# A selective-scan, attention and expert kernel: decay and scan of a tile in two halves of 512 columns

## The edit

In images 1 to 3 the decay and the scan of a tile are each made in two instructions of 512 columns, one PSUM bank each; the second half of the scan starts from the last state of the first. The first half of a decay waits only for the first half of the scan before it. VectorE's order becomes: first half of tile 0, input product, second half of tile 0, both halves of tile 1, first half of tile 2, output product, second half of tile 2, input product. The decay semaphore now counts halves. Image 0 keeps its instructions.

```diff
--- before.py
+++ after.py
@@ -149,6 +149,7 @@
         qk_copy = sem("query_key_product_copied")
         qk_store = sem("query_key_product_stored")
         da_done = sem("da_done")
+        scan_half = sem("scan_first_half_done")
         scan_done = sem("scan_done")
         hc_done = sem("hc_done")
         acc_done = sem("acc_done")
@@ -218,6 +219,7 @@
                 230, 232, 234, 236, 238, 239, 241, 245, 250, 250, 250, 250)
         E_B = NE * NH
         PAIRS_B = E_B * PAIRS
+        FIRST_TILES = K * N * CT
 
         block = ctx.enter_context(nc.Block())
 
@@ -324,6 +326,13 @@
                         m = k * N + DT_N + j
                         at[next(c for c in range(pieces(m, 0)[0], PACE[-1]) if c % PIECES == 0 and c not in at)] = (k, j)
             return at
+
+        def scan_half_at(k, i):
+
+            return half_at(1 - i if k % 2 else i)
+
+        def half_at(s):
+            return slice(s * HALF, (s + 1) * HALF)
 
         def rev(ap, k):
             return ap[:, ::-1] if k % 2 else ap
@@ -604,9 +613,18 @@
 
                     act.wait_ge(dt_read, dt_use(kk, j, NH - 1) + 1)
 
-                act.wait_ge(scan_done, (kk * N + n) * CT + (CT + j))
-                act.activation(banks(DA, 2), dt[:, k % 2, j, :], ACT.Exp,
-                               scale=nega[:, j, n + k * N:n + k * N + 1]).then_inc(da_done, 1)
+                t, rate = (kk * N + n) * CT + j, nega[:, j, n + k * N:n + k * N + 1]
+                if is_int(b, 0):
+                    act.wait_ge(scan_done, CT + t)
+                    act.activation(banks(DA, 2), dt[:, k % 2, j, :], ACT.Exp, scale=rate).then_inc(da_done, 2)
+                    return
+                if t == FIRST_TILES:
+                    act.wait_ge(scan_done, CT + t)
+                else:
+                    act.wait_ge(scan_half, t - FIRST_TILES)
+                act.activation(banks(DA), dt[:, k % 2, j, scan_half_at(k, 0)], ACT.Exp, scale=rate).then_inc(da_done, 1)
+                act.wait_ge(scan_done, CT + t)
+                act.activation(banks(DA + 1), dt[:, k % 2, j, scan_half_at(k, 1)], ACT.Exp, scale=rate).then_inc(da_done, 1)
 
             def fold(t):
 
@@ -924,14 +942,30 @@
                 if j == 0:
 
                     dve.wait_ge(row_free, b_use(kk, n, len(columns(b)) - 1) + 2)
-                dve.wait_ge(da_done, t + 1)
+                dve.wait_ge(da_done, 2 * t + (2 if is_int(b, 0) else 1))
 
                 if is_int(b, 0) and j < SUM_PE:
                     dve.wait_ge(acc_pe, (k * N + n) * SUM_PE + (j + 1))
                 else:
                     dve.wait_ge(acc_done, t + 1)
-                dve.tensor_tensor_scan(rev(h[:, j, :], k), rev(banks(DA, 2), k), rev(dbu[:, n % 2, j, :], k),
-                                       0.0, ALU.mult, ALU.add).then_inc(scan_done, 1)
+                if is_int(b, 0):
+                    dve.tensor_tensor_scan(rev(h[:, j, :], k), rev(banks(DA, 2), k), rev(dbu[:, n % 2, j, :], k),
+                                           0.0, ALU.mult, ALU.add).then_inc(scan_done, 1)
+                else:
+                    part = scan_half_at(k, 0)
+                    dve.tensor_tensor_scan(rev(h[:, j, part], k), rev(banks(DA), k), rev(dbu[:, n % 2, j, part], k),
+                                           0.0, ALU.mult, ALU.add).then_inc(scan_half, 1)
+
+            def scan_rest(b, k, n, j):
+
+                if is_int(b, 0):
+                    return
+                t = ((b * K + k) * N + n) * CT + j
+                part, edge = scan_half_at(k, 1), HALF if k % 2 else HALF - 1
+                dve.wait_ge(da_done, 2 * t + 2)
+                dve.wait_ge(scan_half, t - FIRST_TILES + 1)
+                dve.tensor_tensor_scan(rev(h[:, j, part], k), rev(banks(DA + 1), k), rev(dbu[:, n % 2, j, part], k),
+                                       h[:, j, edge:edge + 1], ALU.mult, ALU.add).then_inc(scan_done, 1)
 
             def outputs(b, k, n):
 
@@ -964,9 +998,11 @@
                 side(0)
                 if not last:
                     inputs(b, k, n + 1, 0)
+                scan_rest(b, k, n, 0)
                 scan(b, k, n, 1)
                 if after and last:
                     step_input(*after, 1)
+                scan_rest(b, k, n, 1)
                 if after and n == DT_N:
                     split_rest(*after)
                 side(1)
@@ -977,8 +1013,9 @@
                     split_half(*after, new_rows)
                 elif first and not last:
                     inputs(b, k, n + 1, 1)
+                scan(b, k, n, 2)
                 outputs(b, k, n)
-                scan(b, k, n, 2)
+                scan_rest(b, k, n, 2)
                 if new_rows is not None and not first:
                     split_half(*after, new_rows)
                 if not last:
```

## What the kernel has to compute

```python
def step(h, inp):                        # one position of the sequence
    dtt, ut, bt, ct = inp
    dA = jnp.exp(dtt[..., None] * A)     # the decay
    h = h * dA + (dtt * ut)[..., None] * bt[:, :, None, :]
    y = jnp.einsum('bkdn,bkn->bkd', h, ct)
    return (h, y)
_, ys = jax.lax.scan(step, h0, (dt_l, u_l, B_l, C_l))
...
t = t + attention(ln(t))
t = t + experts(ln(t))
```

## The kernel as it stood

| | |
|---|---|
| time, median of 3 | 4522.96 us (4521.86 to 4524.62) |
| profiled execution, its time | 4523.6 us |
| its span in the profile | 4521.5 us |
| TensorE (PE) busy | 3552.3 us, 79% |
| VectorE (DVE) busy | 3293.0 us, 73% |
| GpSimd (POOL) busy | 3081.6 us, 68% |
| ScalarE (ACT) busy | 2003.7 us, 44% |
| scans (L933), 768 | 1755.6 us, 2286 ns each |
| idle before the scans | 206.7 us, of which 183.7 ended by ScalarE's decay |
| mean granted TensorE clock | 0.867 of full speed |

### One profiled run, no edit

How to read it: one execution, slowest core, us unless ns; L and a number is a source line. 1 busy time by engine, 2 the same in 40 slices (tenths; PEclk the granted TensorE clock), 3 DMA queues, 4 the chain that set the end, 5 groups by cost and what they waited for, 6 DMA issues and landing times.

```text
span 4521.5 us, 26449 instructions
## 1 busy us (share of the span) xinstructions
PE 3552.3 (79%) x8960; PEld 1647.1 (36%) x9068; DVE 3293.0 (73%) x2096; ACT 2003.7 (44%) x2076; POOL 3081.6 (68%) x1423
## 2 busy tenths in 40 slices
PE   5655565467899998476999898376998986889999
PEld 2222222135434333145334343154343332644444
DVE  6898888989788787888788887898888886210000
ACT  2434344343565655354555555344655554211111
POOL 3787677788788887788788888798888886000000
PEclk8777777778799999677899999687999998989999
DMA  2111111101222222111222232101222221012222
GB/s 80 48 47 43 42 42 57 48 33 55 74 94 93 93 96 105 55 37 55 88 89 98 89 106 83 57 33 54 98 98 94 100 100 64 22 35 70 77 77 70
DMA packets 79295, 316.23 MB, mean 70 GB/s; under 512 B 9116, under 2 KB 16172, under 8 KB 79160
## 3 DMA queue, kind: packets, MB, share of 16 engines
q1 hardware_dynamic: 79160, 314.53, 20.2%
HBM read 306.57 MB, written 7.93 MB: 70 GB/s over the span
## 4 chain that ended last, share of the span: by engine, by line
PE 32%; DVE 28%; POOL 13%; ACT 13%; issue 12%; another core or an unknown queue 1%; DMA 0%; POOLq 0%; SPq 0%; DVEq 0%; ACTq 0%
DVE h L933 16%; PE ps L1434 10%; PE ps L1452 9%; POOL h L502 7%; POOL acc L518 6%; DVE dbu L918 6%; ACT ps L608 5%; PE ps L1182 3%; PE ps L1301 3%; ACT L608 2%; DVE dtu L909 2%; PE ps L1224 2%; ACT hid L727 1%; ACT L727 1%; PE ps L1333 1%
## 5 line engine op out<-in xcount | busy, mean ns | idle before, releaser
L502 POOL TENSOR_TENSOR h<-h,cbc 128x1024 f32<-128x1024 f32 (+1 forms) x768 | 1582.6, 2063 | 580.5 <-DVE h L933 578.4
L933 DVE TENSOR_TENSOR_SCAN h<-ps,dbu 128x1024 f32<-128x1024 f32 x768 | 1755.6, 2286 | 206.7 <-ACT ps L608 183.7
L608 ACT ACTIVATE ps<-dt,ch 128x1024 f32<-128x1024 f32 x768 | 858.8, 1118 | 1643.2 <-DVE h L933 1641.3
L518 POOL TENSOR_TENSOR acc<-acc,h 128x1024 f32<-128x1024 f32 x620 | 1465.3, 2376 | 146.4 <-DVE h L944 88.7
L1452 PE MATMUL ps<-hid,ring 128*128 128x512 f32 x2304 | 1087.5, 614 | 2.8 <-issue 1.2
L1434 PE MATMUL ps<-xln,ring 128*128 128x512 f32 x2304 | 1073.0, 610 | 14.1 <-DVE h L944 10.6
L918 DVE TENSOR_TENSOR dbu<-dtu,ps 128x1536 f32<-128x1536 f32 (+2 forms) x576 | 898.5, 1560 | 217.3 <-PE ps L1267 160.4
L1452 PEld LDWEIGHTS ps<-hid,ring 128*128 128x128 f32 x2304 | 448.6, 196 | 557.4 <-issue 530.4
L1434 PEld LDWEIGHTS ps<-xln,ring 128*128 128x128 f32 x2304 | 452.9, 197 | 537.2 <-issue 529.7
L1267 PE MATMUL ps<-bcs,sel 128*128 128x512 bf16 (+2 forms) x501 | 195.2, 390 | 341.6 <-DVE dbu L918 262.1
L727 ACT ACTIVATE hid<-ps,b_sb 128x512 f32<-128x512 f32 x384 | 253.4, 685 | 440.0 <-PE ps L1434 438.2
(11 more groups left out here) (129 smaller groups left out, 2235.8 us busy)
## 6 DMA issues: line engine op xcount, KB each, us to landing
ring<-in_wpk SPq DMA_DIRECT2D x192, 768.0 KB, 4.2
cbc<-c_rows SPq DMA_DIRECT2D x256, 512.0 KB, 3.7
spare<-in_x SPq DMA_DIRECT2D x7, 1536.0 KB, 8.2
out<-x SPq DMA_DIRECT2D x4, 1536.0 KB, 5.3
ring<-qk_rows SPq DMA_DIRECT2D x4, 576.0 KB, 6.0
ring<-in_wqkv SPq DMA_DIRECT2D x4, 576.0 KB, 7.1
tmp<-in_gmat SPq DMA_DIRECT2D x4, 448.0 KB, 4.0
u<-in_x SPq DMA_DIRECT2D x1, 1536.0 KB, 9.3
```

Source lines behind the costliest of these rows:

```text
L502: pool.tensor_tensor(h[:, j, first:], h[:, j, first:], cbc[:, n % 2, first:], ALU.mult).then_inc(hc_done, 1)
L518: pool.tensor_tensor(acc[:, j, :], so_far[:, j, :], h[:, j, :], ALU.add).then_inc(acc_done, count)
L608: act.activation(banks(DA, 2), dt[:, k % 2, j, :], ACT.Exp, scale=nega[:, j, n + k * N:n + k * N + 1]).then_inc(da_done, 1)
L933: dve.tensor_tensor_scan(rev(h[:, j, :], k), rev(banks(DA, 2), k), rev(dbu[:, n % 2, j, :], k), 0.0, ALU.mult, ALU.add).then_inc(scan_done, 1)
```

## Expected

The prediction took VectorE and TensorE to share the bound in images 1 to 3, waiting in turn over the single row bank. Its terms, -70 + 55 + 40, made about +25 us: 4548 us expected, range 4470 to 4630.

## Measured

Slower: a run takes 5.2% more time than it did.

The kernel with the change took 4758.2 us (median, 4756.76 to 4765.47) against 4523.66 us for the kernel before: a ratio of 1.0522, with a 95% interval of 1.0504 to 1.054. It is 235 us slower; the forecast was 4548 us, with 4630 us as the upper end.

The account below looks back on a forecast made before the run.

Parts of the forecast that it names:

- scans in two instructions: Scans of images 1 to 3 on VectorE: two halves cost 0.1 us more for each of 576 tiles, near 55 us.
- half decays that start scans earlier: ScalarE's decays: a scan starts about 0.5 us earlier at 35 waits in 500 us, saving about 70 us.
- products between the halves: VectorE's order: ScalarE's queue passes tile 2's decay on later, about 0.9 us in a third of 138 slots, near 40 us.
- 1.2 us delay of the output product: VectorE's output product, and with it the row bank, comes 1.2 us later; no term in the sum.
- fixed 0.2 us in each instruction: VectorE products: 1024 columns take 1.22 us, 1536 take 1.73 us, so about 0.2 us is fixed.

## Looking back

### Why the prediction was wrong

**The direction was right and the size was not.** Forecast was +25 us; measured was +235 us. The forecast was a sum of three terms: +55 us for scans in two instructions, -70 us for half decays that start scans earlier, and +40 us for products between the halves. The runs give the first two only together, as images 1 to 3 with the products outside the halves took 2939.5 us against 2943.7 in the kernel before:

| term | forecast | measured |
|---|---|---|
| half scans and half decays, images 1 to 3 | +55 - 70 = -15 us | -4 us |
| image 0, which keeps its instructions | nothing | +24 us |
| products between the halves (added to that) | +40 us | +215 us |
| sum | +25 us | +235 us |

**The step that failed is the price of the order.** The main cause of the result is that VectorE does its products between the halves of a scan. With the same half scans and half decays but the products outside, the kernel took 4543.5 us, 20 us over the kernel before; with the products between, 4758.2 us. The forecast had 40 us for this, 0.9 us in each of 46 slots, and it was 215 us. VectorE's idle time, from the groups of each page (before scans: all scan lines together), in us:

| kernel | time | VectorE busy | idle before scans | before input products | before output products |
|---|---|---|---|---|---|
| before | 4523.4 | 3293.0 | 206.7 | 217.3 | 56.7 |
| split scans, whole decays, no product between | 4671.8 | 3406.4 | 320.1 | 173.2 | 35.5 |
| split scans and decays, no product between | 4543.5 | 3407.4 | 176.7 | 177.3 | 44.5 |
| only the input product between (tile 0) | 4577.2 | 3375.5 | 223.8 | 209.6 | 26.6 |
| only the output product between (tile 2) | 4657.7 | 3424.8 | 273.9 | 202.0 | 11.6 |
| the change | 4758.2 | 3403.6 | 301.5 | 294.9 | 4.3 |

The last row less the third: 125 us more before scans, 118 us more before input products, 40 us less before output products and 4 us less busy, which is 199 of the 215 us.

**How the order costs it: a late decay now holds up work that does not need it.** Before, VectorE made the output product after tile 1, and only then asked for the decay of tile 2. Now the first half of the scan of tile 2 comes first. Counted by tile in the trace of the changed kernel, 178 of the 231 us that half scans waited for ScalarE lie before tile 2, in 76 waits; with the products outside it is 28 of 65 us. In 55 of the 76 waits the row that the output product needs was made before the wait began, so the product could have run in its place. The wait is long where ScalarE's queue has a GELU or a softplus with a table load on each side of it. In the slot from 1317.30 us of the changed kernel that is 1.28 us to load, 1.11 to compute and 1.28 to load back; VectorE idles 3.91 us, then makes the output product, and GpSimd had waited 4.98 us for it. The prediction saw a late decay with one product less to hide it, and took 0.9 us in a third of 138 slots; the waits are 178 / 76 = 2.3 us each. With Exp in place of the experts' GELU, which removes the loads around it, the products between the halves cost 78 us instead of 215. By that, 137 us hang on these table loads.

On the loads, the Trainium skill, ScalarE: Activation LUTs, section What ACT_TABLE_LOAD costs, gives about 1283 ns for a load and another 1380 ns of drain for each switch. The trace has 1283 ns for the load, but no such drain: the load at 1319.73 starts 0.02 us after the activation ahead of it, and its own activation follows at 1321.02, 1.29 us later.

**The other part is the row bank.** The prediction named the 1.2 us delay of the output product and gave it no price. TensorE makes every row in one bank and works in order. Its wait for that product to free the bank went from 41.8 to 244.5 us, and while it waits, expert matmuls queued behind stand still as well: from 1250 to 1500 us TensorE was busy 214.0 us instead of 232.4. The row for the next input product then comes late: VectorE's wait for it went from 160.4 to 234.9 us. With Exp in place of GELU this part stays: TensorE waits 200.0 us for the output product, against 69.2 with the products outside, and VectorE 274.0 us for rows, against 182.4. So most of the 78 us left there seems to go with this part: VectorE idles 91 us more before input products and only 14 us more before scans. But its waits for decays, 85.8 us against 34.9, and GpSimd's for the output product, 193.0 us against 61.4, are longer too, and no run separates them. That GpSimd in turn holds up the scans does not show: VectorE's waits for it are 17.9 us against 18.1.

**The two placements add up to more than their sum.** The output product between the halves of tile 2 alone costs 114 us, the input product between those of tile 0 alone 34 us, both 215 us. The second half of tile 0 comes after the input product, and the second half of the decay of tile 1 waits for it, with ScalarE's whole queue behind it. In the trace of the change one such half decay, at 1362.77 us, waited 3.19 us. With the input product alone between the halves VectorE's waits for decays double, from 64.9 to 134.5 us. That this is what makes tile 2's decay late is an argument from the order of the queue; what is measured is the 67 us that the two cost together beyond their sum.

**The split itself was sized at 0.1 us a tile.** The reading of a fixed 0.2 us in each instruction was near (the first half, 1.22 us, taken twice is 0.15 us over the 2.29 us of the whole), but two things were left out. The timeline of the kernel with whole decays and the halves of each scan side by side:

```profile
1326.43 1.22 DVE L956 TENSOR_TENSOR_SCAN h<-ps,dbu 128x512 f32<-128x512 f32 x1
1327.76 1.28 DVE L967 TENSOR_TENSOR_SCAN h<-ps,h,dbu 128x512 f32<-128x512 f32 x1
1328.96 1.73 DVE L936 TENSOR_TENSOR dbu<-dtu,ps 128x1536 f32<-128x1536 f32 x1
```

The second half takes 1.28 us, 0.06 more than the first, and starts 1.33 us after it, not 1.15: it needs the first half's last state, so the usual overlap of 0.08 us turns into a pause of 0.11. The pair takes 1328.96 - 1326.43 = 2.53 us from start to next start, where a whole scan in the kernel before took 2.20, so 0.33 us a tile; times 576 tiles that is 190 us of VectorE's time against 55 forecast. The Trainium skill, VectorE: DVE Perf Modes, section The TRN2 errata, gives about 150 cycles as the measured fixed term of a VectorE instruction and says that many small tiles pay the latency of each instruction where a large one pays it once. The trace agrees: two halves are busy 1.22 + 1.28 us where the whole took 2.29.

**The gain of the half decays was undersized, too.** The forecast took 0.5 us off each wait of a scan for its decay in 2,070 us, 70 us. With half scans and half decays side by side VectorE waited 64.9 us for decays in images 1 to 3, in 56 waits, where it had waited 183.7 us in 163: 119 us less. How much of that the half decays bring by themselves stays open. The kernel with half scans and whole decays was 128 us slower than that with half decays, but 93 of its 213.1 us of waits for decays lie behind table loads that came late for another reason, a semaphore raised by 2. That the two terms come to -4 us where -15 was forecast is therefore luck: both were too small, and they cancel.

**Image 0 had no term.** It was taken as unchanged, and became 22 to 24 us longer in every kernel that has half scans in images 1 to 3: with the products outside the halves, the first scan of image 1 starts at 882.1 us instead of 858.5. VectorE waits 12.6 us for decays in image 0, in 17 waits, where the kernel before has none. Its decays differ in one thing, the semaphore raised by 2 instead of 1. In the trace the wait then stands ahead of the table load, and 16 loads wait 19.6 us for a scan. That this is the whole 24 us was not tested.

### What to carry to other kernels

In an in-order queue, put work whose inputs are ready ahead of the work whose input comes late, not behind it; the order before had the output product there as cover for the decay, and moving it cost more than the split won. Splitting an instruction so that its producer can run half a step ahead can pay for itself (here 119 us less wait against 190 us more of VectorE's time, and in images 1 to 3 an even result), but count the fixed part, the pause between dependent halves and a longer second half. Where one bank is passed between engines, the instruction that frees it is on the path of both, so a delay of that instruction has to be priced with the engine that waits for the bank. And when one part of a change is undone to price another, look in the trace for what else moved: here a semaphore raised by 2 put the waits ahead of the table loads, and spoiled the comparison.

### What the runs showed of the hardware

In these kernels a decay that raises its semaphore by 1 had its table load made during the wait for the scan (3 of 161 loads in images 1 to 3 waited for a scan), while one that raises it by 2 had it made after the wait (87 of 161), and where no load was needed it started 0.10 us after the end of the scan instead of 0.03 (medians). A scan that starts from a state in memory took 1279 ns for 512 columns against 1210 ns with the constant 0.0 as its start (means of 576 each in the changed kernel). The dependent second half started 0.11 us after the end of the first with nothing else between them; with a product between, the instructions followed each other with the usual overlap (1322.88 + 1.20 us against a next start at 1324.00 in the changed kernel). And removing the table loads around the experts' activation saved only 25 us with the products outside the halves, but 162 us with products between them: the cost of a late queue depended on what its consumer had put behind the wait.
